# One narrow product for the value sums, beta and the query sums of two token groups, with the rows copied out by DMA

**Profiler page.** One profiled execution on the slowest core, in us unless ns is written; L12 is line 12 of the kernel. 1 busy time (PEld: TensorE's weight loads), 2 busy tenths in 40 slices (PEclk: granted clock), 3 DMA queues, 4 the chain that ended last, 5 costly groups with the idle time before them and its releaser, 6 DMA issues.

```text
span 83.0 us, 1825 instructions; the slowest of 8 cores (81.7 to 83.0 us)
## 1 busy us (share of the span) xinstructions
PE 77.3 (93%) x584; PEld 71.9 (87%) x584; DVE 54.6 (66%) x263; ACT 40.1 (48%) x93; POOL 27.1 (33%) x47
## 2 busy tenths in 40 slices
PE   4996999989998999899999999999999999999960
PEld 4995989747985898799999999999999999999950
DVE  0155798896099547999536165889695777657580
ACT  4303474796886999587897979910200000000000
POOL 5030122839986599990483004000000000000000
PEclk9999999999999999999999999999999999999999
DMA  0978997000000000000000000000020000200003
GB/s 14 155 139 227 381 375 292 16 0 0 0 0 0 0 12 0 0 4 0 0 0 0 0 12 0 0 0 0 0 71 0 0 0 0 95 0 12 0 1 94
DMA packets 2026, 3.94 MB, mean 47 GB/s; under 512 B 352, under 2 KB 1504, under 8 KB 1760
## 3 DMA queue, kind: packets, MB, share of 16 engines
q1 hardware_dynamic: 1872, 3.81, 15.8%
q10 hardware_dynamic: 144, 0.01, 0.1%
HBM read 3.29 MB, written 0.52 MB: 46 GB/s over the span
## 4 chain that ended last, share of the span: by engine, by line
PE 67%; DVE 11%; ACT 8%; DMA 7%; issue 3%; SPq 1%; DVEq 0%
PE down_ps L1263 32%; DMA attn_in<-in_attn 7%; PE up_ps L1250 7%; PE up_ps L1247 7%; PE up_ps L1248 6%; PE up_ps L1243 2%; PE ps L1096 2%; PE up_ps L1100 2%; DVE x_tm L844 2%; PE ps L1230 2%; DVE h_lo L715 2%; DVE x_tm L707 2%; ACT n_tm L482 2%; DVE bn_all L636 1%; ACT hidden_cm L541 1%
## 5 line engine op out<-in xcount | busy, mean ns | idle before, releaser
L1263 PEld LDWEIGHTS down_ps<-w_gated,hidden_cm 128*128 128x128 f32 x248 | 28.4, 192 | 0.3
L1263 PE MATMUL down_ps<-w_gated,hidden_cm 128*128 128x128 f32 x248 | 28.5, 275 | 0.0
L541 ACT ACTIVATE hidden_cm<-up_ps 128x384 f32<-128x384 f32 (+1 forms) x48 | 20.4, 455 | 8.7 <-PE up_ps L1250 7.2
L844 DVE SCALAR_TENSOR_TENSOR x_tm<-down_ps,comb_tm,x_tm 128x128 f32<-128x128 f32 x62 | 18.2, 345 | 6.9 <-PE down_ps L1263 6.8
L1247 PE MATMUL up_ps<-h_hi,w_hi 128*128 128x384 f32 (+1 forms) x40 | 14.6, 365 | 0.0
L1250 PE MATMUL up_ps<-h_lo,w_hi 128*128 128x384 f32 (+1 forms) x40 | 13.1, 328 | 0.3 <-DVE h_lo L715 0.3
L1248 PE MATMUL up_ps<-h_hi,w_lo 128*128 128x384 f32 (+1 forms) x40 | 13.0, 325 | 0.0
L383 POOL TENSOR_TENSOR r<-mv,minus_half 128x3 f32<-128x3 f32 (+1 forms) x6 | 4.8, 805 | 11.3 <-DVE mv L645 11.3
L1106 PE MATMUL down_ps<-warm 128*128 128x128 bf16 x80 | 7.2, 260 | 1.0 <-DVE warm L928 1.0
L1250 PEld LDWEIGHTS up_ps<-h_lo,w_hi 128*128 128x128 f32 x40 | 7.5, 188 | 0.6 <-DVE h_lo L715 0.6
L1247 PEld LDWEIGHTS up_ps<-h_hi,w_hi 128*128 128x128 f32 x40 | 7.5, 188 | 0.6 <-ACT hidden_cm L541 0.2
(11 more groups left out here) (138 smaller groups left out, 101.5 us busy)
## 6 DMA issues: line engine op xcount, KB each, us to landing
w<-in_w1T SPq DMA_DIRECT2D x1, 1024.0 KB, 9.0
w<-in_w2T SPq DMA_DIRECT2D x1, 1024.0 KB, 12.0
x_tm<-in_x SPq DMA_DIRECT2D x2, 192.0 KB, 6.4
attn_in<-in_attn SPq DMA_DIRECT2D x1, 264.0 KB, 5.9
wmod_sb<-in_wmod SPq DMA_DIRECT2D x1, 256.0 KB, 6.5
out<-x_tm SPq DMA_DIRECT2D x1, 192.0 KB, 1.9
out<-x_tm SPq DMA_DIRECT2D x3, 64.0 KB, 1.7
x_tm<-in_x SPq DMA_DIRECT2D x1, 128.0 KB, 3.1
```

The source lines that it names most:

```text
L541: nc.scalar.activation(hidden_of(g, e)[:, f], src, ACT.Gelu).then_inc(gelu_done, 1)
L844: ins = nc.vector.scalar_tensor_tensor(out=x2_tm[:, at], in0=down_bank(g, e, t), scalar=comb_tm[:, g.first_tile + t, e:e + 1], in1=x2_tm[: ...
L1263: ins = nc.tensor.matmul(down_bank(g, e, t), hidden_of(g, e)[:, f, tile(t)], w2_gated[:, e, f, :], start=f == 0, stop=f == 1)
```

**Old kernel.**

| | before |
|---|---|
| median of 3 runs | 84.48 us (84.34 to 84.61) |
| the profiled execution | 84.8 us, span 83.0 us |
| TensorE busy | 77.3 us, 93% of the span |
| VectorE busy | 54.6 us, 66% |
| ScalarE busy | 40.1 us, 48% |
| GpSimd busy | 27.1 us, 33% |
| granted TensorE clock | 1.0 on all cores |
| chain that ended last | TensorE 67%, VectorE 11%, ScalarE 8%, DMA 7%, issue 3% |

**Reference program.**

```python
# x: (8, 1024, 128), one batch entry a core; NH = 16 heads of D = 8; E = 8 experts, K = 2, F = 256
mod = (silu(c) @ wmod)                       # shifts sa, sb; scales ca, cb; gates ga, gb
h = layernorm(x) * (1 + ca) + sa
q, k, v = h @ Wq, h @ Wk, h @ Wv             # (S, NH, D)
beta = sigmoid(h @ Wbeta + b_beta)           # (S, NH)
# scan over tokens, state hs of (NH, D, D):
#   hs = hs * beta_t + (k_t * v_t.sum(-1))[:, :, None, :];   o_t = einsum('hj,hjk->hk', q_t, hs)
y = h + o @ Wo + b_o
x = x + ga * (layernorm(y) * ln_g + ln_b)
h = layernorm(x) * (1 + cb) + sb
rn = layernorm(h) * ln_gamma + ln_beta
comb = top-2 of softmax(rn @ gate_w.T)       # each expert's weight per token
out = sum over e of comb_e * (gelu(h @ w1_e.T) @ w2_e.T)
x = x + gb * out
```

**Modification.** For groups B and C the three products for value sums, beta and query sums become one, `project_narrow`, with 80 columns of weights: 16 value sums at rows 0 to 15 of the result, 16 query sums at 32 to 47, 16 betas at 64 to 79 and zeros between. ScalarE adds the biases and makes the sigmoid on those rows (`narrow_vq`, `narrow_beta_root`, `narrow_beta`). Three DMA transfers for each group then copy each row to the 8 channels of its head, in SBUF; for B ScalarE issues them, for C SyncE does. VectorE's steps of B and C wait for these transfers, and o is made from two SBUF operands. Group A keeps its three products. The biases take two small products and one VectorE step more (`bias_narrow`, `shift_narrow`), and GpSimd and VectorE fill the new weights. The lists of all engines are put in a new order, and the number of keep_warm products changes. The diff, cut:

```diff
-        def beta_bank(g):
-            return up_ps[:, 1] if g is A else ps1
-
-        def v_bank(g):
-            return up_ps[:, 2] if g is A else ps0
-
         def k_bank(g):
-            return down_ps[:, 1] if g is A else ps1
-
-        def q_bank(g):
-            return up_ps[:, 0] if g is A else ps0
+            return down_ps[:, 1] if g is A else ps0
...
-        head_sums = sb("head_sums", [P, 2, HEADS])
+        ROWS = 32
+        of_heads = {"v": slice(0, HEADS), "q": slice(ROWS, ROWS + HEADS), "beta": slice(2 * ROWS, 2 * ROWS + HEADS)}
+        VQ, NARROW = slice(0, ROWS + HEADS), slice(0, 2 * ROWS + HEADS)
+        narrow_w = sb("narrow_w", [P, 2 * ROWS + HEADS])
+        first_of_head = sb("first_of_head", [P, 2 * ROWS + HEADS])
+        minus_b_beta = sb("minus_b_beta", [P, 1])
+        narrow_bias = sb("narrow_bias", [P, 1])
...
+            def spread_heads(g, which, ready, dst):
+                sp.wait_ge(ready, g.k)
+                src = narrow_cm[of_heads[which], g.tok].rearrange("h (o n) -> h o n", o=1)
+                sp.dma_start(dst[:, g.tok], src.broadcast_to([HEADS, HEAD, g.n])).then_inc(spread[which], 16)
+
+            def spread_all(g):
+                spread_heads(g, "v", vq_done, vsum_cm)
+                spread_heads(g, "beta", beta_done, beta_cm)
+                spread_heads(g, "q", vq_done, q_cm)
+
             sp.dma_start(w2[:], w2T).then_inc(w2_loaded, 16)
+            spread_all(C)
...
+            nc.gpsimd.memset(narrow_w[:], 0.0).then_inc(narrow_zero, 1)
+            nc.gpsimd.memset(first_of_head[:], 0.0).then_inc(narrow_zero, 1)
+            pool.wait_ge(narrow_zero, 2)
+            nc.gpsimd.affine_select(out=first_of_head[:, of_heads["beta"]], in_=first_of_head[:, of_heads["beta"]],
+                                    compare_op=ALU.not_equal, fill=1.0, base=0, pattern=[[-HEAD, HEADS]],
+                                    channel_multiplier=1).then_inc(first_set, 1)
...
-            def vsum(g):
-                act.wait_ge(v_ps_done, nth(g))
+            def vsum_a():
+                act.wait_ge(v_ps_done, 1)
                 act.wait_ge(bias_part_done, 2)
-                nc.scalar.activation(vsum_cm[:, g.tok], v_bank(g)[:, 0:g.n], ACT.Identity,
+                nc.scalar.activation(vsum_cm[:, A.tok], up_ps[:, 2, 0:A.n], ACT.Identity,
                                      bias=minus_bias_part[:, OF_V:OF_V + 1]).then_inc(vsum_done, 1)
 
-            def beta_root(g):
-                act.wait_ge(beta_ps_done, nth(g))
+            def beta_root_a():
+                act.wait_ge(beta_ps_done, 1)
                 act.wait_ge(bias_part_done, 1)
-                nc.scalar.activation(beta_tanh[:, g.tok], beta_bank(g)[:, 0:g.n], ACT.Tanh, scale=0.5,
+                nc.scalar.activation(beta_tanh[:, A.tok], up_ps[:, 1, 0:A.n], ACT.Tanh, scale=0.5,
                                      bias=half_beta_shift[:]).then_inc(beta_tanh_done, 1)
 
-            def beta(g):
+            def beta_a():
+                act.wait_ge(beta_tanh_done, 1)
+                nc.scalar.activation(beta_cm[:, A.tok], beta_tanh[:, A.tok], ACT.Identity, scale=0.5, bias=half[:])\
+                    .then_inc(beta_a_done, 1)
+
+            def narrow_vq(g):
+                act.wait_ge(narrow_ps_done, g.k)
+                act.wait_ge(narrow_bias_done, 1)
+                nc.scalar.activation(narrow_cm[VQ, g.tok], ps1[VQ, 0:g.n], ACT.Identity, bias=narrow_bias[VQ])\
+                    .then_inc(vq_done, 1)
+
+            def narrow_beta_root(g):
+                act.wait_ge(narrow_ps_done, g.k)
+                act.wait_ge(narrow_bias_done, 1)
+                nc.scalar.activation(beta_tanh[of_heads["beta"], g.tok], ps1[of_heads["beta"], 0:g.n], ACT.Tanh,
+                                     scale=0.5, bias=narrow_bias[of_heads["beta"]]).then_inc(beta_tanh_done, 1)
+
+            def narrow_beta(g):
                 act.wait_ge(beta_tanh_done, nth(g))
-                nc.scalar.activation(beta_cm[:, g.tok], beta_tanh[:, g.tok], ACT.Identity, scale=0.5, bias=half[:])\
-                    .then_inc(beta_done, 1)
+                nc.scalar.activation(narrow_cm[of_heads["beta"], g.tok], beta_tanh[of_heads["beta"], g.tok],
+                                     ACT.Identity, scale=0.5, bias=half[of_heads["beta"]]).then_inc(beta_done, 1)
+
+            def spread_by_act(g, which, ready, dst):
+                act.wait_ge(ready, g.k)
+                src = narrow_cm[of_heads[which], g.tok].rearrange("h (o n) -> h o n", o=1)
+                act.dma_start(dst[:, g.tok], src.broadcast_to([HEADS, HEAD, g.n])).then_inc(spread[which], 16)
+
+            def spread_all_by_act(g):
+                spread_by_act(g, "v", vq_done, vsum_cm)
+                spread_by_act(g, "beta", beta_done, beta_cm)
+                spread_by_act(g, "q", vq_done, q_cm)
...
-            beta_root(A)
-            vsum(A)
-            beta(A)
+            beta_root_a()
+            vsum_a()
+            beta_a()
             normalize("1", B)
             modulate_h(B)
             copy_rows()
-            beta_root(B)
-            vsum(B)
-            beta(B)
+            narrow_beta_root(B)
+            narrow_vq(B)
+            narrow_beta(B)
+            spread_all_by_act(B)
+            round_w1(0)
...
-            vsum(C)
             gelu(A, 3, 1)
             gelu(A, 4, 0)
-            beta_root(C)
+            round_w1(3)
             gelu(A, 4, 1)
             gelu(A, 5, 0)
             gelu(A, 5, 1)
-            normalize("2", B)
+            narrow_vq(C)
             gelu(A, 6, 0)
-            beta(C)
+            narrow_beta_root(C)
+            narrow_beta(C)
             gelu(A, 6, 1)
             gelu(A, 7, 0)
-            round_w1(3)
+            normalize("2", B)
+            modulate_h2(B)
+            exp_root(A)
+            gelu(A, 7, 1)
...
             def key_value(g):
 
                 dve.wait_ge(k_ps_done, nth(g))
-                dve.wait_ge(vsum_done, nth(g))
+                if g is A:
+                    dve.wait_ge(vsum_done, 1)
+                else:
+                    dve.wait_ge(spread["v"], 16 * g.k)
                 dve.wait_ge(bias_part_done, 2)
                 nc.vector.scalar_tensor_tensor(out=kv_cm[:, g.tok], in0=k_bank(g)[:, 0:g.n],
                                                scalar=minus_bias_part[:, OF_K:OF_K + 1], in1=vsum_cm[:, g.tok],
                                                op0=ALU.add, op1=ALU.mult).then_inc(kv_done, 1)
 
             def scan(g):
-                dve.wait_ge(beta_done, nth(g))
+                if g is A:
+                    dve.wait_ge(beta_a_done, 1)
+                else:
+                    dve.wait_ge(spread["beta"], 16 * g.k)
                 dve.wait_ge(kv_done, nth(g))
                 if g.k:
                     dve.wait_ge(scan_done, g.k)
@@ -682,11 +743,16 @@
 
             def read_state(g):
                 dve.wait_ge(scan_done, nth(g))
-                dve.wait_ge(q_ps_done, nth(g))
-                dve.wait_ge(bias_part_done, 3)
-                nc.vector.scalar_tensor_tensor(out=o_cm[:, g.tok], in0=q_bank(g)[:, 0:g.n],
-                                               scalar=minus_bias_part[:, OF_Q:OF_Q + 1], in1=state_cm[:, g.tok],
-                                               op0=ALU.add, op1=ALU.mult).then_inc(o_done, 1)
+                if g is A:
+                    dve.wait_ge(q_ps_done, 1)
+                    dve.wait_ge(bias_part_done, 3)
+                    ins = nc.vector.scalar_tensor_tensor(out=o_cm[:, g.tok], in0=up_ps[:, 0, 0:g.n],
+                                                         scalar=minus_bias_part[:, OF_Q:OF_Q + 1], in1=state_cm[:, g.tok],
+                                                         op0=ALU.add, op1=ALU.mult)
+                else:
+                    dve.wait_ge(spread["q"], 16 * g.k)
+                    ins = nc.vector.tensor_tensor(o_cm[:, g.tok], q_cm[:, g.tok], state_cm[:, g.tok], ALU.mult)
+                ins.then_inc(o_done, 1)
...
                 dve.wait_ge(attn_loaded, 16)
-                nc.vector.tensor_reduce(head_sums[:, n, :], by_head((wv, wq)[n]), AX_X, ALU.add)\
+                dve.wait_ge(narrow_zero, 1)
+                nc.vector.tensor_reduce(narrow_w[:, of_heads["vq"[n]]], by_head((wv, wq)[n]), AX_X, ALU.add)\
                     .then_inc(head_sums_done, 1)
...
+            def shift_narrow():
+                dve.wait_ge(narrow_bias_ps_done, 1)
+                nc.vector.tensor_scalar(narrow_bias[VQ], ps1[VQ, 2:3], -1.0, None, ALU.mult)
+                nc.vector.tensor_scalar(narrow_bias[of_heads["beta"]], ps1[of_heads["beta"], 2:3], -0.5, None, ALU.mult)\
+                    .then_inc(narrow_bias_done, 1)
...
             modulation_b()
-            read_state(A)
+            shift_query()
             sign_gates()
             floor_gates()
             gated_gain()
+            shift_narrow()
+            read_state(A)
+            stats("1", C)
```

(229 more changed lines are left out.)

71 lines of the change are left out of this document (30 added, 41 removed).

**Forecast.** From 19.68 to 78.78 us the chain of waits was taken to run nearly all through TensorE. Products removed -1.3, waits filled -0.9, later start +0.7 and new waits +0.7 gave -0.8 us: 83.7 us, range 82.7 to 84.9.

**Effect.** The kernel now needs 9.9% more time.

The changed kernel took 92.81 us (92.69 to 92.97, 4 runs) against 84.53 us (84.34 to 84.61) before: ratio 1.0991, 95% interval 1.0953 to 1.1029. The forecast was 83.7 us. The profiled execution took 92.97 us with a span of 91.2 us on the slowest core. The eight cores did not do alike, and one line a core tells most of it.

A forecast was written before the change was run, and what follows sets the result against it.

The forecast's parts named there:

- allowance for new waits: In groups two and three, key_value, scan and read_state must wait for copied rows to land: 0.7 us lost.
- products removed: The third group's value, beta and query products become one, saving two of about 0.65 us each: 1.3 us less.
- waits filled: TensorE's idle waits before the second group's up products are filled by group one's down products: 0.9 us less.
- moved turn: turn_n1 of the third group, now ahead of the first up product: 0.5 us of the 1.2 us delay, not lost.
- later start: First up product near 20.9 us, after more warming products, turn_n1 and ScalarE's issues: 1.2 us delay, 0.7 us lost.
- The rival: Spreads landing a microsecond later, or ScalarE issues costing twice, hold TensorE's queue: about 85.2 us; slower had chance 0.18.

**Why the prediction was wrong.**

The forecast was 83.7 us, 0.8 us faster; the kernel took 92.81 us, 8.3 us slower. Two things were missed, of unlike size: the clock, which the forecast took as whole, and at whole clock the size of two terms.

**The main cause of the measured 92.8 us is TensorE's granted clock.** In each of the four executions two to six cores, always in pairs, had 0.81 instead of 1.00, in the profiled one from about 26 us to the end. Its lowered cores span 90.5 to 91.2 us; the cores beside them, same program and same execution, 83.4 to 84.4 us. Up to 36.5 us a lowered core lost almost nothing: it only stood still for 0.81 us there where a core at full clock did for 1.45. From then on TensorE has little but products, an up product took 0.20 us instead of 0.17 or 0.18, and the rest took 54.6 us instead of 47.7: with that the slowest core ended 7.0 us (91.2 - 84.2) behind a core at full clock, about 7 us of the 8.3. The step that failed is a term put at nothing: the forecast took the clock as 1.00, because every row of the kernel before had it, and no term or rival had a fall. Run again on one chip, the changed kernel fell in 5 of 6 executions (93.13 us) and the kernel before in none of 7; on another chip, minutes later, the changed kernel fell in none of 5 and took 86.45 us against 84.81. The fall thus goes with this kernel, and with something that differs between the two sets besides it, the chip or the hour, which were not parted. The Trainium skill, "TensorE: Matmul & The Clock Gate", Part 1, describes such a state: a peak-current limit that takes the whole die to 13/16 of 2.4 GHz, 81.2%, once three of its cores run dense products. The value agrees with the 0.81 of the traces; that the whole die goes does not, since in the profiled execution one pair of each die fell and the other kept 1.00, and the kernel before ran its products on all eight cores at 1.00. That the limit is one of current, no run here shows.

**What in the change brings the fall on is open.** Filling the 1.25 us pause of TensorE near 18 us left the clock at 1.00, and so did taking the copies out with the pause kept, but both only ran where the changed kernel was not seen to fall. The same holds for a pause of 1.14 us put into the kernel before, which also left it at 1.00. Where the changed kernel did fall, only one variant ran beside it, with the copies issued by SyncE: it fell as often (5 of 6), so ScalarE's issuing is not the cause. The pauses, the copies and the load of the products in the new order all remain possible.

**The second miss holds on every chip: the copies take about 4 us, not 1.9 us.** The forecast took 1.9 us from a store of 192 KB to memory, and let the beta rows of the third group land near 32 us and TensorE's sum with o begin near 33.7 us. On a core at full clock the copy was issued at 30.19 us and ran 3.98 us, the scan started at 34.20 and the sum at 36.46 us, after TensorE had stood still for 1.45 us. The allowance for new waits was 0.7 us, half of that. The "DMA: Bandwidth & Descriptors" page of the Trainium skill, Anatomy of one DMA, gives about 2.0 us fixed plus bytes by 436 GB/s for the path that GpSimd issues. Carried over to these copies, that page gives an estimated 2.5 us for 192 KB; they are issued by ScalarE and SyncE and take 3.7 to 4.4 us on that core, so the measurement decides.

**The saving is real, but over-sized.** The forecast had 1.3 us of products removed and 0.9 us of waits filled, 2.2 us in all. Without the copies the changed kernel took 83.85 us against 84.69 on one chip (ratio 0.9913) and 84.04 against 84.81 on another (0.9883), a gain of 0.7 to 1.0 us; its first up product started at 20.3 us against 19.7 before, of which the forecast counted 0.5 us as a moved turn and not as lost, so it had some 2.0 us coming by the forecast. Most of the gap is the 0.9 us. It added up waits of weight loads (0.65 and 0.39 us), but the products themselves stood still for less, 0.33 and 0.22 us, and a new wait of 0.40 us for the normalized rows of the second group took most of it back: from 30 to 34 us TensorE was busy for 3.67 of 4 us before and 3.60 without the copies. The 1.3 us were not measured alone.

**The later start came out, partly by another path.** Three issues by ScalarE were taken at 0.43 us each from SyncE's issues of loads, 1.2 us in all, and took 0.62, 0.59 and 1.25 us. Even so h2 of the first group was done at 20.58 us against 20.5 forecast, and the first up product, expected near 20.9 us, came at 20.8, 1.1 us later than before. On the core read here the last wait ahead of it was not for h2 but for the turn of the third group's rows, which waited for kv of the second group behind the 3.7 us copy of its value sums. The forecast had no such wait, so that its time fitted is in part luck.

At whole clock, on the chip where nothing fell, the sum thus reads about: 1.1 us saved, not 2.2 (0.9 us faster without the copies, and the 0.2 us of later start left there); 0.6 us lost by the later start, against 0.7; 1.45 us of new standstill, against 0.7. That makes about 1.0 us slower. Measured were 1.3 (ratio 1.015); where the 0.3 us between them go was not found.

**The rival was the right one, but too small.** It said that copies a microsecond late, or issues at twice the cost, would hold TensorE's queue and give about 85.2 us. The beta copy came 2 us late (3.98 us against 1.9) and ScalarE's issues took 2.46 us against 1.2, and at full clock that gave 86.45 us. With the clock fallen it is far off.

**What to carry to other kernels.**

A copy that replaces products has its landing time, not its bytes, on the path: before products of 0.65 us each are traded for copies inside SBUF, take the landing time from a copy of the same kind (here about 4 us, where a store of as many bytes took 1.9), and check that there is so much other work until someone needs it. Read the granted clock of each core before anything else: when the same program spans 84 us on one core and 91 on the next, no difference in the order of the work explains it. And run the unaltered kernel on the same chip beside any kernel that seems to cure such a fall; here two variants that looked like cures had run only where the unaltered kernel was not seen to fall, and so showed nothing.

**What the runs showed of the hardware.**

- A third value of TensorE's granted clock, 0.81, which comes to pairs of cores within one execution and stays to the end. With the changed kernel it came in 9 of 10 executions of two sets and in none of 5 of a third, on another chip; in its profiled execution near 26 us, with SyncE as the issuer near 41 us on one pair. On a lowered core an up product took 0.20 us instead of 0.17 or 0.18, and the part of the kernel from 36.5 us on 14% longer (54.6 us against 47.7). None of the 29 executions of the kernel before beside the experiments had it.
- Three copies of 16 rows of 1.5 KB, each spread to 8 partitions, keep the DMA engines busy without moving much. Stages of core 5 of the changed kernel, and of the kernel before during its loads:

```profile
30.00:34.20 4.20, 3.80 (x35) 3.61 (x34) 2.41 (x12) 3.02 (x9) 4.20 (x6) 1.00 0.86 125
```

```profile
10.00:14.00 4.00, 3.92 (x34) 3.57 (x34) 3.45 (x17) 2.48 (x6) 0.85 (x1) 1.00 0.97 365
```

  At 0.86 busy the copies move 125 GB/s; the loads move 365 GB/s at 0.97. What in the copies is slow, reading 16 partitions or writing 128, was not tried.
- The third of three copies issued in a row took 1.25 us of ScalarE's queue, twice the first two (0.62 and 0.59). With SyncE as the issuer it was the same, 0.65, 0.59 and 1.24 us, where SyncE's issues of plain loads take about 0.43.
- Without the 35 warming products TensorE was busy for 0.24 of the 1.4 us before 17.4 us on one core, and the clock went to 0.50 for 6.8 us; every core had such a stretch, of 3.4 or 6.8 us. With the warming products no kept trace has one there.
